# Expert results scattered to (choice, token) rows, and combinations that load plain rows

## The chip, the cores and the metric

The kernel runs on one core of a Trainium2 chip. The metric is device time in microseconds (us), the median of several executions. One core has TensorE (PE in the rows; its weight loads are PEld), VectorE (DVE), ScalarE (ACT), GpSimd (POOL) and SyncE (SP). SP and ACT issue plain DMAs from their queues; POOL issues the indirect ones, whose row numbers stand in SBUF.

## The reference

The program is two layers on 8 batches of 512 tokens, 128 channels each (4096 tokens, 32 tiles of 128). In each layer a mixture of experts stands between an attention-like part and the residual stream. What matters here is the mixture:

```python
logits = x @ gate_w                               # x: normed tokens [4096, 128], 8 experts
mult, sel = _sparse_mixer_routing(logits)         # two choices per token, one weight each
w = jnp.sum(mult[:, :, None] * (sel[:, :, None] == jnp.arange(E)), axis=1)
h = silu(einsum('th,ehf->etf', x, w1)) * einsum('th,ehf->etf', x, w3)      # f = 512
out = einsum('etf,efh,te->th', h, w2, w)
```

In the end each token's row becomes its residual row plus the weighted outputs of its two chosen experts. Before this the first layer has a chunked scan (stage `scan_layer` takes the sum and then scans), behind it the second has causal attention between two gated mixings (`gated_attention_gated`).

## The kernel before, in words

The stages follow one another, with a barrier between blocks: route(0), experts(0), scan layer, route(1), experts(1), attention.

**route** ranks the tokens by expert, so that every choice of a token gets a slot. An expert's slots are padded to whole spans of 256 (SPAN is 2 tiles), 39 spans in all (SPANS). A matmul into `INV` inverts this: `TOKEN[p, s]` is the token that sits in row p of slot tile s; empty slots name token 2048. `SLOT[j][p, t]` is the slot of choice j of token 128 t + p.

**run_experts** loops over the 39 spans. POOL issues two indirect DMAs for each (one for each tile), which gather 128 token rows of `XS` into `XB` (4 buffers). PE turns the rows (`turn_x`, line 652), does the up projections, silu on ACT, the product on DVE, and the down projection. ACT copies the result to `Y` (4 buffers), and SP stores it to the slots' own rows of `YS`, in slot order (line 542). DVE also splits the next span's weights into a high part (the CAST of line 564) and a low part (the TENSOR_TENSOR of line 566). `turn_x(i + 1)` stands in PE's program in iteration i, between the first half of the gates and the rest:

```python
for i in range(SPANS):                       # POOL
    some_wait(pool, x_turned, i - IN + 1)    # IN = 4
    for t in range(SPAN):
        nc.gpsimd.indirect_dma_start(XB[:, i % IN, t, :], None, XS, ...TOKEN[:, at:at + 1]...)
```

**combine** is used by both later stages. For each batch of 4 tiles POOL issues 8 indirect DMAs (tile by tile, choice by choice, line 718), which gather the expert rows of the batch's tokens from `YS` into `GB` (two batches' room); DVE adds them with their weights to X (`first_half` line 732, `second_half` line 742), and signals `added`.

In the **scan layer** POOL's program is: the gathers of batch 0, half of batch 1, then for each batch the layernorm's statistics (`ln.finish`, lines 250 to 269, and line 1025) and the gathers of the batch two later. In the middle of `ln.finish` ACT makes a guess of the root (lines 239 and 241); ACT's own order has that ahead of the exponential of `EDT` (line 986). In the **attention** POOL begins with the gathers of four batches; DVE's program waits for the load of `FW` first, then sums batch 0. There SP's queue feeds every attention step with loads and stores of `qk_scratch` and `max_scratch`.

Of the kernel before, what the change touches and what calls it, by code (L numbers as in the profile page):

```python
# [8 lines left out]
F32 = mybir.dt.float32  # L9
# [11 lines left out]
P = 128  # L21
# [31 lines left out]
for _name, _width in (("ident", P), ("before", P), ("ones", P), ("rev", TILES * E), ("newexp", E * TILES),  # L53
                      ("tile0", SPANS), ("iota", P), ("token", CHOICES), ("cos", S), ("sin", S), ("newchunk", S)):
    CONST[_name] = slice(_at, _at + _width)
    _at += _width
# [4 lines left out]
def constant_table():  # L61
# [12 lines left out]
    c[:, CONST["token"]] = p[:, None] + P * (np.arange(CHOICES) // 2)[None, :] - MIDDLE  # L74
# [29 lines left out]
def build_macaron(nc, x, consts, gate_w, w1, w3, w2, vecs, conv_diag, in_proj, head_mix, out_proj, ffn_w, w_qkv, head_rows, w_o, masks, out):  # L104
    with ExitStack() as ctx:
# [7 lines left out]
        SLOT = [sb(f"SLOT{j}", [P, TILES], U32) for j in range(2)]  # L113
# [5 lines left out]
        YS = nc.dram_tensor("ys_scratch", (SLOT_TILES * P, D), F32).ap()  # L119
# [158 lines left out]
        def experts(k):  # L278
# [4 lines left out]
            with ExitStack() as inner:  # L283
                loaded = {s: sem(f"{n}{s}_loaded") for s in ("table", "gate", "w13", "w2", "rest")} if k == 0 else None
                EID = sb(n + "EID", [1, SPANS], I32, inner)
                TOKEN = sb(n + "TOKEN", [P, SLOT_TILES], U32, inner)
                t8 = lambda s: sb(n + s, [P, TILES, E], F32, inner)
# [3 lines left out]
                route(k, n, loaded, EID, TOKEN, AL, NUM, PR, M, exp_done)  # L291
                run_experts(n, EID, TOKEN, AL, NUM, PR, M)

        def route(k, n, loaded, EID, TOKEN, AL, NUM, PR, M, exp_done):

            with ExitStack() as c:
# [25 lines left out]
                INV = ps(n + "INV", [P, SLOT_TILES], F32, c)  # L322
# [14 lines left out]
                with nc.Block() as block:  # L337
# [24 lines left out]
                    def _(dve):  # L362
# [85 lines left out]
                        ch.link(nc.vector.tensor_scalar(TOKEN[:], INV[:], float(MIDDLE), None, ALU.add))  # L448

                    @block.scalar  # L450
                    def _(act):
# [15 lines left out]
                        act.wait_ge(slots_ready, 1)  # L467
                        for j in range(2):
                            nc.scalar.activation(SLOT[j][:], SLOTF[:, :, j], ACT.Copy)

                    @block.tensor
                    def _(pe):
# [29 lines left out]
                        for t in range(TILES):  # L502
                            if t % TPART == 0:
                                pe.wait_ge(rows_ready, 2 * (t // TPART + 1))
                            for j in range(2):
                                last = nc.tensor.matmul(INV[:], ROW1[:, t, :, j], TILEX[:, t, :, j],
                                                        start=(t + j == 0), stop=(t + j == TILES))
                        last.then_inc(inverse_done, 1)

        def run_experts(n, EID, TOKEN, AL, NUM, PR, M):  # L510
            IN = OUT = 4
            with ExitStack() as c:
# [5 lines left out]
                Y = sb(n + "Y", [P, OUT, SPAN, D], F32, c)  # L518
                KEEP = sb(n + "KEEP", [P, TILES, E], F32, c)
# [8 lines left out]
                 weight_link) = (sem(n + s) for s in (  # L528
                    "x_turned", "high_ready", "low_ready", "w_high", "w_ready", "g_done", "silu_done", "u_done", "h_ready", "y_done",
                    "y_ready", "weight_link"))  # L530
                ys_t = YS.rearrange("(i p) d -> p i d", p=P)
# [5 lines left out]
                with nc.Block() as block:  # L537
                    @block.sync
                    def _(sp):
                        for i in range(SPANS):  # L540
                            sp.wait_ge(y_ready, i + 1)
                            sp.dma_start(ys_t[:, i * SPAN:(i + 1) * SPAN, :], Y[:, i % OUT]).then_inc(rows_out[i % OUT], 16)
                        for u in range(OUT):
                            sp.wait_ge(rows_out[u], 16 * len(range(u, SPANS, OUT)))

                    @block.gpsimd
                    def _(pool):

                        for i in range(SPANS):
                            some_wait(pool, x_turned, i - IN + 1)  # L550
                            for t in range(SPAN):
# [3 lines left out]
                                    bass.IndirectOffsetOnAxis(ap=TOKEN[:, at:at + 1], axis=0)).then_inc(rows_in[i % IN], 16)  # L555

                    @block.vector
                    def _(dve):
# [42 lines left out]

                        weights(0)
                        low_x(0)
                        for i in range(SPANS):
                            if i + 1 < SPANS:
                                weights(i + 1)
                            hidden(i, 0)
# [7 lines left out]
                    def _(act):  # L615
# [87 lines left out]
        def combine(n, c):  # L703
# [5 lines left out]
            fetched = [sem(f"{n}fetched{u}") for u in range(BUF)]  # L709
# [1343 lines left out]
```

## Time and profile before

| | us |
|---|---|
| median of 3 runs | 1200.58 |
| all runs | 1195.17, 1200.58, 1200.86 |
| profiled execution | 1200.07 |
| its span, first to last instruction | 1198.1 |
| PE busy in it | 985.3 (82%) |
| DVE busy | 817.4 (68%) |
| ACT busy | 572.5 (48%) |
| POOL busy | 438.5 (37%) |

The span is the time between the first and the last instruction that the profile saw; 1.97 us of the execution lie around it. Busy shares are means over stages that have different limits, so they say little on what a change in one stage is worth.

### The profile page before, as it was taken

What the parts mean: (1) busy time and instruction counts of PE and PEld (TensorE: products, weight loads), DVE (VectorE), ACT (ScalarE), POOL (GpSimd) and SP (SyncE); (2) the same over time, 40 slices, a digit from 0 to 9 for tenths busy, and PEclk for the clock granted to TensorE, in tenths of its full rate; (3) what the DMA queues carried; (4) which work ended last, traced back from release to release, by engine and by line L of the source; (5) the groups of instructions that cost most, each with busy time, mean ns of one, the idle gap of its engine ahead of it and who ended that gap; (6) DMA issues with size and microseconds to landing.
All of it is one profiled execution on the core that took longest, in us unless ns stands there. A gap on an engine that the chain in (4) does not pass through costs nothing. (4 is left out here: it accounts for less than half of the span.)

```text
span 1198.1 us, 20284 instructions
## 1 busy us (share of the span) xinstructions
PE 985.3 (82%) x6587; PEld 738.0 (62%) x6620; DVE 817.4 (68%) x1652; ACT 572.5 (48%) x1142; POOL 438.5 (37%) x922
## 2 busy tenths in 40 slices
PE   4469999982587863799999746899999898999986
PEld 4369999981234432799999723555555554555555
DVE  6668777752698967677777465876767675776736
ACT  1023333332577861233333353456656565665674
POOL 0064444407777320644443076242534403021111
PEclk9999999995888985799999968999999998999998
DMA  9312222212111000122222135434344242434202
GB/s 293 104 45 54 54 56 55 54 33 64 32 41 42 21 27 10 47 56 54 58 54 54 37 114 140 122 91 129 88 127 140 75 118 77 131 86 132 80 2 71
DMA packets 86519, 91.98 MB, mean 77 GB/s; under 512 B 20624, under 2 KB 57616, under 8 KB 86352
## 3 DMA queue, kind: packets, MB, share of 16 engines
q1 hardware_dynamic: 76248, 70.18, 20.0%
q0 software_dynamic: 9088, 18.63, 6.8%
q10 hardware_dynamic: 1080, 1.87, 0.5%
q8 instruction: 55, 0.90, 0.3%
q14 instruction: 48, 0.39, 0.1%
HBM read 61.01 MB, written 30.67 MB: 77 GB/s over the span
## 5 line engine op out<-in xcount | busy, mean ns | idle before, releaser
L553 POOL DMA_INDIRECT m_XB<-xs_scratch,m_TOKEN x156 | 168.3, 1079 | 283.7 <-PE m_xp L652 147.9
L1573 ACT ACTIVATE a_PT<-a_scoret 128x512 f32<-128x512 f32 x320 | 185.5, 602 | 158.1 <-PE a_scoret L1762 121.7
L1355 DVE TENSOR_REDUCE a_RAW<-a_score 128x4 f32<-128x1024 f32 x128 | 154.9, 1215 | 101.0 <-remote 63.4
L626 ACT ACTIVATE m_G<-m_gp 128x512 f32<-128x512 f32 x156 | 93.6, 600 | 149.4 <-PE m_gp L665 148.2
L581 DVE TENSOR_TENSOR m_H<-m_up,m_G 128x512 f32<-128x512 f32 x156 | 107.3, 688 | 82.5 <-issue 71.8
L718 POOL DMA_INDIRECT c_GB<-ys_scratch,SLOT x128 | 126.4, 988 | 101.1 <-issue 34.8
L1749 PE MATMUL a_score<-a_KPAD,a_Q 128*128 128x512 f32 x320 | 147.3, 466 | 11.0 <-DMA a_KPAD<-qk_scratch 6.8
L1762 PE MATMUL a_scoret<-a_QPAD,a_K 128*128 128x512 f32 x320 | 151.0, 473 | 3.4 <-ACT a_PT L1573 2.7
L682 PE MATMUL m_yp<-W,m_H 128*128 x1248 | 152.2, 275 | 1.9 <-DVE m_H L581 1.9
L682 PEld LDWEIGHTS m_yp<-W,m_H 128*128 128x128 f32 x1248 | 146.2, 192 | 2.2 <-issue 2.2
L193 POOL TENSOR_TENSOR a_ln_m<-a_ln_ST 128x4 f32<-128x4 f32 x20 | 4.2, 208 | 275.2 <-DVE a_ln_ST L162 275.2
L661 PE MATMUL m_up<-m_XH,m_WC 128*128 128x256 f32 x312 | 101.1, 324 | 0.0
L566 DVE TENSOR_TENSOR m_WC<-WS,m_WC 128x1024 fp32r<-128x1024 f32 x78 | 95.6, 1225 | 2.7
L665 PE MATMUL m_gp<-m_XL,m_WC 128*128 128x256 f32 x312 | 90.4, 290 | 0.6 <-DVE m_XL L574 0.4
L661 PE MATMUL m_gp<-m_XH,m_WC 128*128 128x256 f32 x312 | 89.6, 287 | 0.9 <-ACT m_XH L621 0.9
L662 PE MATMUL m_gp<-m_XH,m_WC 128*128 128x256 f32 x312 | 89.3, 286 | 0.0
L665 PE MATMUL m_up<-m_XL,m_WC 128*128 128x256 f32 x312 | 88.7, 284 | 0.0
L662 PE MATMUL m_up<-m_XH,m_WC 128*128 128x256 f32 x312 | 88.7, 284 | 0.0
L1762 PEld LDWEIGHTS a_scoret<-a_QPAD,a_K 128*128 128x128 f32 x320 | 60.7, 190 | 28.5 <-ACT a_PT L1573 15.0
L1778 PE MATMUL a_ctxp<-a_PT,a_V 128*32 128x512 f32 (+3 forms) x1024 | 77.3, 443 | 0.0
L632 ACT ACTIVATE m_Y<-m_yp 128x256 f32<-128x256 f32 x78 | 30.0, 384 | 96.8 <-PE m_yp L682 96.8
L1749 PEld LDWEIGHTS a_score<-a_KPAD,a_Q 128*128 128x128 f32 x320 | 61.6, 194 | 20.9 <-DMA a_KPAD<-qk_scratch 13.3
(347 smaller groups left out, 2084.1 us busy)
## 6 DMA issues: line engine op xcount, KB each, us to landing
ys_scratch<-m_Y SPq DMA_DIRECT2D x78, 128.0 KB, 1.8
a_Q<-qk_scratch SPq DMA_DIRECT2D x32, 256.0 KB
a_K<-qk_scratch SPq DMA_DIRECT2D x31, 256.0 KB
qk_scratch<-a_HI SPq DMA_DIRECT2D x28, 256.0 KB, 3.4
a_KPAD<-qk_scratch SPq DMA_DIRECT2D x126, 48.0 KB
a_QPAD<-qk_scratch SPq DMA_DIRECT2D x124, 48.0 KB
WS<-in_w_dram SPq DMA_DIRECT2D x2, 2048.0 KB, 13.0
qk_scratch<-a_LO SPq DMA_DIRECT2D x14, 256.0 KB, 3.8
```

The lines of the kernel that those rows point to most:

```text
L553: nc.gpsimd.indirect_dma_start(XB[:, i % IN, t, :], None, XS, bass.IndirectOffsetOnAxis(ap=TOKEN[:, at:at + 1], axis=0)).then_inc(rows_in[ ...
L566: nc.vector.tensor_tensor(WC[:, i % 2:i % 2 + 1, L1:L3 + 1], whole, WC[:, i % 2:i % 2 + 1, G1:G3 + 1].bitcast(F32), ALU.subtract).then_inc ...
L581: nc.vector.tensor_tensor(H[:, i % 2, half, :], up[half][:], G[:, half, :], ALU.mult).then_inc(h_ready, 1)
L661: nc.tensor.matmul(part, WC[:, i % 2, high, rows], x_high, start=True, stop=False)
L662: nc.tensor.matmul(part, WC[:, i % 2, low, rows], x_high, start=False, stop=False)
L665: last = nc.tensor.matmul(part, WC[:, i % 2, high, rows], x_low, start=False, stop=True)
L682: last = nc.tensor.matmul(yp[i % 2][:, t * D:(t + 1) * D], H[:, i % 2, f // 2, at:at + P], W2[:, bass.ds(expert, 1), f, :], start=(f == 0) ...
L718: nc.gpsimd.indirect_dma_start(GB[:, at, :], None, YS, bass.IndirectOffsetOnAxis(ap=SLOT[j][:, t:t + 1], axis=0)).then_inc(fetched[at], 16)
L1355: nc.vector.tensor_reduce(out.rearrange("p o j -> p (o j)"), read, axis=AX.XY, op=ALU.max).then_inc(max_done, 1)
L1573: nc.scalar.activation(PT[:, s % 2, u, :], scoret[u % 2][:], ACT.Exp, scale=SCALE).then_inc(exp_done, 1)
L1749: last = nc.tensor.matmul(bank, Q[:, s % 2, qt * P:(qt + 1) * P], KPAD[:, s % 2, :, kb * P:(kb + 1) * P], start=True, stop=(qt != kb))
L1762: last = nc.tensor.matmul(scoret[u % 2][:], K[:, s % 2, kb * P:(kb + 1) * P], QPAD[:, s % 2, :, qt * P:(qt + 1) * P], start=True, stop=(qt ...
```

## The change

`YS` gets 8192 rows ahead of its slots: row j x 4096 + t is for choice j of token t, and behind them every slot has a spare row of its own. route writes two inverses instead of one (`INV[0]`, `INV[1]`, one for each choice), from which `TOKEN` and, in the experts' stage, `PLACE` are made: the row of `YS` to which each slot's result goes. The constants number the tokens so that no number is zero. POOL stores the results with two indirect DMAs for each span, which scatter rows of `Y` by `PLACE`; the scatter of span i - 6 stands ahead of the gathers of span i (BEHIND is 6), the last six spans' scatters at the end. SP stores nothing there now. The combinations have no indirect DMA: SP loads a batch with two plain DMAs, one for each choice, of 512 rows each. ACT no longer copies the slots.

```diff
-                ch.link(nc.vector.tensor_scalar(TOKEN[:], INV[:], float(MIDDLE), None, ALU.add))
+                ch.link(nc.vector.tensor_copy(SECOND[:], INV[1][:]))
+                ch.link(nc.vector.tensor_tensor(SIGNED[:], INV[0][:], SECOND[:], ALU.add))
+                ch.link(nc.vector.scalar_tensor_tensor(out=LESS[:], in0=SIGNED[:], scalar=0.0, in1=SIGNED[:],
+                                                       op0=ALU.is_gt, op1=ALU.subtract))
+                ch.link(nc.vector.tensor_scalar(TOKEN[:], LESS[:], -1.0, float(MIDDLE), ALU.mult, ALU.add))
...
-                        for i in range(SPANS):
-                            sp.wait_ge(y_ready, i + 1)
-                            sp.dma_start(ys_t[:, i * SPAN:(i + 1) * SPAN, :], Y[:, i % OUT]).then_inc(rows_out[i % OUT], 16)
...
+                        def scatter(i):
+                            pool.wait_ge(y_ready, i + 1)
+                            for t in range(SPAN):
+                                at = i * SPAN + t
+                                nc.gpsimd.indirect_dma_start(
+                                    YS, bass.IndirectOffsetOnAxis(ap=PLACE[:, at:at + 1], axis=0),
+                                    Y[:, i % OUT, t, :], None).then_inc(rows_out[i % OUT], 16)
 
                         for i in range(SPANS):
+                            if i == BEHIND:
+                                pool.wait_ge(placed, 1)
+                            if i >= BEHIND:
+                                scatter(i - BEHIND)
                             some_wait(pool, x_turned, i - IN + 1)
...
+                        for i in range(SPANS - BEHIND, SPANS):
+                            scatter(i)
...
+                        def places_of_slots():          # DVE, in span 0; six small instructions
...
+                            nc.vector.tensor_tensor(PLACE[:], FAR[:], SPARE, ALU.add).then_inc(placed, 1)
...
-                            some_wait(act, rows_out[i % OUT], 16 * (i // OUT))
+                            some_wait(act, rows_out[i % OUT], 16 * SPAN * (i // OUT))
...
-            def on_pool(pool, b, tiles=range(TPB)):
-                for u in tiles:
-                    some_wait(pool, added, (b - 2) * TPB + u + 1)
-                    for j in range(2):
-                        t, at = b * TPB + u, (b % 2 * TPB + u) * 2 + j
-                        nc.gpsimd.indirect_dma_start(
-                            GB[:, at, :], None, YS,
-                            bass.IndirectOffsetOnAxis(ap=SLOT[j][:, t:t + 1], axis=0)).then_inc(fetched[at], 16)
+            def load(eng, b):
+                some_wait(eng, added, (b - 1) * TPB)
+                for j in range(2):
+                    rows = slice(j * T + b * S, j * T + (b + 1) * S)
+                    eng.dma_start(by_choice[:, b % 2, :, j, :],
+                                  YS[rows, :].rearrange("(t p) d -> p t d", p=P)).then_inc(fetched[b % 2 * 2 + j], 16)
```

The first place is POOL's program from the start of the first experts' stage to the statistics of the scan layer (`m_XB` is the gather of tokens, `c_GB` that of the combination, `s_ln` the statistics). Before:

```order
L546 UNCONDITIONAL_BRANCH
L553 DMA m_XB<-xs_scratch,m_TOKEN 128x128 x78
L537 UNCONDITIONAL_BRANCH
L1014 UNCONDITIONAL_BRANCH
L718 DMA c_GB<-ys_scratch,SLOT 128x128 x12
L250 ISA
```

and now, the pair of gathers and the pair of scatters alternating 33 times where the three dots stand:

```order
L551 UNCONDITIONAL_BRANCH
L569 DMA m_XB<-xs_scratch,m_TOKEN 128x128 x12
L557 DMA ys_scratch<-m_Y,m_PLACE 18176x128 x2
L569 DMA m_XB<-xs_scratch,m_TOKEN 128x128 x2
...
L557 DMA ys_scratch<-m_Y,m_PLACE 18176x128 x12
L545 UNCONDITIONAL_BRANCH
L1049 UNCONDITIONAL_BRANCH
L251 ISA
```

78 indirect DMAs of this stage have become 156, and the 12 that stood ahead of the first statistics are gone.

The second place is SP's program at the same boundary: the stores of the experts, then the scan layer's weights (`s_CONVD` to `s_OUTP`) and the stores of its normed rows (`xs_scratch<-s_XF`). Before:

```order
L542 DMA ys_scratch<-m_Y 128x2x128 x39
L537 UNCONDITIONAL_BRANCH
L794 UNCONDITIONAL_BRANCH
L796 DMA s_CONVD<-in_conv_diag_dram 128x512
L797 DMA s_INP<-in_in_proj_dram 128x512
L798 DMA s_MIX<-in_head_mix_dram 128x128
L799 DMA s_OUTP<-in_out_proj_dram 128x128
L803 DMA xs_scratch<-s_XF 128x4x128 x8
```

and now:

```order
L823 UNCONDITIONAL_BRANCH
L748 DMA c_GB<-ys_scratch 128x4x128 x4
L827 DMA s_CONVD<-in_conv_diag_dram 128x512
L828 DMA s_INP<-in_in_proj_dram 128x512
L829 DMA s_MIX<-in_head_mix_dram 128x128
L830 DMA s_OUTP<-in_out_proj_dram 128x128
L748 DMA c_GB<-ys_scratch 128x4x128 x6
L838 DMA xs_scratch<-s_XF 128x4x128
L748 DMA c_GB<-ys_scratch 128x4x128 x2
```

The first two batches' loads stand ahead of the weights, the others between the stores.

The third place is SP's program at the start of the attention (`FW`, `a_W`, `a_PT` (the masks) and `a_WO` are loaded there, `head_rows` are written to `qk_scratch`). Before:

```order
L1231 DMA FW<-in_ffn_w_dram 128x384
L1233 DMA a_W<-in_w_qkv_dram 128x384
L1233 DMA a_PT<-in_masks_dram 128x1152
L1233 DMA a_WO<-in_w_o_dram 128x128
L1236 DMA qk_scratch<-in_head_rows_dram 16x4096 x4
L1195 DMA qk_scratch<-a_HI 4x8x512 x2
```

and now:

```order
L748 DMA c_GB<-ys_scratch 128x4x128 x4
L1261 DMA FW<-in_ffn_w_dram 128x384
L1263 DMA a_W<-in_w_qkv_dram 128x384
L1263 DMA a_PT<-in_masks_dram 128x1152
L1263 DMA a_WO<-in_w_o_dram 128x128
L1266 DMA qk_scratch<-in_head_rows_dram 16x4096 x4
L748 DMA c_GB<-ys_scratch 128x4x128 x4
L1223 DMA qk_scratch<-a_HI 4x8x512 x2
```

Four loads of 256 KB stand ahead of `FW`, and four more behind the head rows. Further on, the loads of batch 4 stand between the loads of attention step 1 and the first store to `max_scratch`, and those of batches 5 to 7 at the end of SP's second step of batches 0 to 2.

## Rows read from the trace of the kernel before

**Rows 1.** experts(0): us; busy PE, PEld, DVE, ACT, POOL; clock, DMA share, GB/s.

```profile
65.70:269.20 203.50, 194.38 (x1638) 192.90 (x1638) 142.53 (x207) 73.08 (x157) 84.64 (x78) 1.00 0.22 52
```

**Rows 2.** The page, part 5: POOL's token gathers, both expert stages.

```profile
L553 POOL DMA_INDIRECT m_XB<-xs_scratch,m_TOKEN x156 | 168.3, 1079 | 283.7 <-PE m_xp L652 147.9
```

**Rows 3.** One span of experts(0) in order of time: start, duration, instruction, idle before.

```profile
127.79 0.38 PE L652 MATMUL m_xp<-CT,m_XB 128*128 128x128 f32 x2
128.10 0.69 DVE L564 CAST m_WC<-WS 128x1024 fp32r x1
128.44 1.16 POOL L553 DMA_INDIRECT m_XB<-xs_scratch,m_TOKEN  x1 [2.46 <-PE m_xp L652]
128.83 1.23 DVE L566 TENSOR_TENSOR m_WC<-WS,m_WC 128x1024 fp32r<-128x1024 f32 x1
...
132.66 0.38 PE L652 MATMUL m_xp<-CT,m_XB 128*128 128x128 f32 x2
```

**Rows 4.** Groups on POOL, 65.7 to 87.5 us: its first 16 gathers.

```profile
L553 POOL DMA_INDIRECT m_XB<-xs_scratch,m_TOKEN x16 | 17.1, 1069 | 69.9 <-POOLq L337 65.3 <-issue 4.6
```

**Rows 5.** In order of time, 80 to 89 us: DVE and POOL.

```profile
80.29 1.23 DVE L566 TENSOR_TENSOR m_WC<-WS,m_WC 128x1024 fp32r<-128x1024 f32 x1
80.71 1.62 POOL L553 DMA_INDIRECT m_XB<-xs_scratch,m_TOKEN  x1 [0.30 <-issue]
82.64 0.94 POOL L553 DMA_INDIRECT m_XB<-xs_scratch,m_TOKEN  x1 [0.30 <-issue]
...
88.83 1.02 POOL L553 DMA_INDIRECT m_XB<-xs_scratch,m_TOKEN  x1 [1.40 <-PE m_xp L652]
```

**Rows 6.** DMA issues: KB of each and median us to landing.

```profile
ys_scratch<-m_Y SPq DMA_DIRECT2D x78, 128.0 KB, 1.8
m_XB<-xs_scratch,m_TOKEN POOLq DMA_INDIRECT x156, 2.7
X<-in_x_dram SPq DMA_DIRECT2D x4, 512.0 KB, 6.2
s_CONVD<-in_conv_diag_dram SPq DMA_DIRECT2D x1, 256.0 KB, 2.6
```

**Rows 7.** The end of experts(0) and the start of the next block, in order of time.

```profile
266.48 0.38 ACT L632 ACTIVATE m_Y<-m_yp 128x256 f32<-128x256 f32 x1 [3.30 <-PE m_yp L682]
269.23 0.34 SPq L796 DMA_DIRECT2D s_CONVD<-in_conv_diag_dram  x1
```

**Rows 8.** DVE at the end of route(0).

```profile
64.27 0.24 DVE L448 TENSOR_SCALAR m_TOKEN<-m_INV 128x78 uint32<-128x78 f32 x1
```

**Rows 9.** The scan layer's first two batches, in order of time.

```profile
281.58 0.87 DVE L234 BATCH_NORM_STATS2 s_ln_ST<-X 128x6 f32<-128x128 f32 x4
...
284.66 0.22 POOL L250 TENSOR_TENSOR s_ln_m<-s_ln_ST 128x4 f32<-128x4 f32 x1
...
302.95 1.02 PE L1088 MATMUL s_pdt<-s_XC,s_INP 128*128 128x512 f32 x2
...
304.21 0.22 POOL L250 TENSOR_TENSOR s_ln_m<-s_ln_ST 128x4 f32<-128x4 f32 x1
...
307.39 0.67 ACT L986 ACTIVATE s_EDT<-s_pdt,VEC 128x512 f32<-128x512 f32 x1
```

**Rows 10.** POOL's wait for statistics later in the scan layer.

```profile
336.80 0.49 POOL L250 TENSOR_TENSOR s_ln_m<-s_ln_ST 128x8 f32<-128x8 f32 x1 [0.56 <-DVE s_ln_ST L234]
```

**Rows 11.** The start of the attention, in order of time.

```profile
686.74 0.35 SPq L1231 DMA_DIRECT2D FW<-in_ffn_w_dram  x1
...
698.77 0.35 DVE L742 SCALAR_TENSOR_TENSOR X<-c_GB,WT,c_ACC 128x128 f32<-128x128 f32 x1 [0.23 <-DMA c_GB<-ys_scratch,SLOT]
...
703.73 1.65 ACT L1518 ACTIVATE a_XN<-X,a_ln_mr,a_ln_v 128x128 f32<-128x128 f32 x4 [4.34 <-DVE a_ln_mr L190]
```

**Rows 12.** SP's queue in the attention's first steps.

```profile
741.96 1.62 SPq L1207 DMA_DIRECT2D a_KPAD<-qk_scratch  x4
744.11 0.34 SPq L1256 DMA_DIRECT2D max_scratch<-a_MXT  x1
```

More of the change, by code:

```diff
@@ L290, in experts, with route @@
                 exp_done = sem(n + "exp_done")
-                route(k, n, loaded, EID, TOKEN, AL, NUM, PR, M, exp_done)
-                run_experts(n, EID, TOKEN, AL, NUM, PR, M)
-        def route(k, n, loaded, EID, TOKEN, AL, NUM, PR, M, exp_done):
+                route(k, n, loaded, EID, (TOKEN, SIGNED, LESS, SECOND), AL, NUM, PR, M, exp_done)
+                run_experts(n, EID, (TOKEN, SIGNED, LESS, SECOND), AL, NUM, PR, M)
+        def route(k, n, loaded, EID, places, AL, NUM, PR, M, exp_done):
+            TOKEN, SIGNED, LESS, SECOND = places
             with ExitStack() as c:
@@ L321, in route @@
                 RK = ps(n + "RK", [P, 2, TILES, E], F32, c)
-                INV = ps(n + "INV", [P, SLOT_TILES], F32, c)
+                INV = [ps(f"{n}INV{j}", [P, SLOT_TILES], F32, c) for j in range(2)]
                 (xn_ready, turned, xt_ready, logits_done, num_ready, choice_ready, ranks_done, route_link,
@@ L505, in _, with run_experts @@
                             for j in range(2):
-                                last = nc.tensor.matmul(INV[:], ROW1[:, t, :, j], TILEX[:, t, :, j],
-                                                        start=(t + j == 0), stop=(t + j == TILES))
+                                last = nc.tensor.matmul(INV[j][:], ROW1[:, t, :, j], TILEX[:, t, :, j],
+                                                        start=(t == 0), stop=(t == TILES - 1))
                         last.then_inc(inverse_done, 1)
-        def run_experts(n, EID, TOKEN, AL, NUM, PR, M):
+        def run_experts(n, EID, places, AL, NUM, PR, M):
+            TOKEN, SIGNED, LESS, SECOND = places
             IN = OUT = 4
@@ L518, in run_experts @@
                 Y = sb(n + "Y", [P, OUT, SPAN, D], F32, c)
+                PLACE = sb(n + "PLACE", [P, SLOT_TILES], U32, c)
+                FAR, USED = (sb(n + s, [P, SLOT_TILES], F32, c) for s in ("FAR", "USED"))
+                SPARE = CT[:, CONST["spare"]]
+                BEHIND = 6
                 KEEP = sb(n + "KEEP", [P, TILES, E], F32, c)
@@ L747, in x_ready @@
                 dve.wait_ge(added, b * TPB + TPB)
[L749 removed]
+            return load, on_vector, x_ready, GB, (first_half, second_half)
         def scan_layer(combine_n):
@@ L800, in _ @@
                         sp.wait_ge(weights_in, 64)
+                        for r in range(2, 4):
+                            load_sums(sp, r)
                         for d in range(B):
+                            if d + 4 < B:
+                                load_sums(sp, d + 4)
                             sp.wait_ge(xf_ready, (d + 1) * TPB)
@@ L1015, in _ @@
                     def _(pool):
-                        gather(pool, 0)
-                        gather(pool, 1, range(2))
                         def body(b, h, a, c):
@@ L1026, in body @@
                                                         ALU.add).then_inc(r1_ready, 1)
-                                if c == 0:
-                                    gather(pool, 1, range(2, TPB))
-                                if c + 2 < B:
-                                    gather(pool, c + 2)
                             elif b is not None:
@@ L1230, in _ @@
                     def _(sp):
+                        for r in range(2):
+                            load_sums(sp, r)
                         sp.dma_start(FW[:], ffn_w).then_inc(fw_in, 16)
@@ L1265, in load_rows @@
                                              by_head[j]).then_inc(scoret_in[s % 2], 16)
+                        for r in range(2, 4):
+                            load_sums(sp, r)
                         sp.wait_ge(rows_in, 64)
@@ L1286, in _ @@
                                 load_score(sp, s + 3)
+                            if g == 1 and b + 5 < B:
+                                load_sums(sp, b + 5)
                             if g == 0 and b + 1 < B:
@@ L1697, in _ @@
                     def _(pool):
-                        for b in range(4):
-                            gather(pool, b)
                         ln.finish(pool, nc.gpsimd, 1, 1)
-                        gather(pool, 4)
                         pool.wait_ge(xn0_ready, 2 * TPB)
```

46 lines of the change are left out of this document (27 added, 19 removed).

## The prediction

> **What bounds the kernel now.** I read the busy shares by stage first. In the first experts' stage PE is busy 194.38 of 203.50 us, at a full granted clock, and POOL 84.64 [rows 1]: PE is the bound there. Then the groups on POOL: it stood idle 147.9 us over both expert stages, waiting until PE had turned a tile and so freed its buffer [rows 2]. One span in order of time says the same. PE turns a span's two tiles at 127.79 and the next span's at 132.66, so the period is 4.87 us, and POOL, which needs 2.71 of them (1.079 for a mean gather and 0.30 of issue, twice), waits 2.46 [rows 2, 3]. Outside the experts the combinations wait for POOL's gathers: the first statistics of the scan layer start at 281.58, 12.35 after its block began at 269.23 [rows 7, 9], and in the attention the last sum of batch 0 waits on a gather [rows 11]. So the question is whether POOL, off the path today, can take two more indirect DMAs in each span, and what the combinations get back for that.
>
> **The price of four indirect DMAs in a span.** An undisturbed gather takes 0.94 and 0.30 of issue, 1.24 together [rows 5]. No indirect store is in the trace; the nearest row is this gather, with the same count of rows and bytes and its row numbers in SBUF too, so I price a scatter alike. Four make 4.98 us. That is already more than PE's 4.87.
>
> It is the lower end, because DVE gets in the way. A gather that started at 80.71, inside a TENSOR_TENSOR that ran from 80.29 to 81.52, took 1.62: it ended 0.81 after that operation's end [rows 5]. One that started at 128.44, inside a CAST that ended at 128.79, took 1.16 and again ended 0.81 behind it [rows 3]. These two operations split the weights once in each span. When POOL runs without a pause, its first 16 gathers take 17.1 us and 0.30 of issue each, 5.48 for four [rows 4]. I take 5.5 for a span. Bounds: 4.98 if nothing is ever held up, and 6.0 if both operations hit a DMA each time. (Of a DMA that starts right at the head of one, 0.94 becomes 0.69 + 0.81 = 1.50 or 1.23 + 0.81 = 2.04, which adds 0.56 and 1.10, 6.64 in all for the worst of phases; half of both is 5.81. I put the upper end between, at 6.0, since the 16 gathers of rows 4 lie at the mean and not at the worst.)
>
> The Trainium skill ("SBUF — State Buffer", section "Who interferes with whom") says that a cast in the two-port mode locks GpSimd out, while a tensor_tensor with two SBUF inputs contends only with GpSimd's reads and is inferred not to hold up descriptor generation. The gather at 80.71 went against the second half: it was held through the whole rest of such an operation. By the page's rule only the CAST would count, which makes a rival below.
>
> **What the lack of time does.** PE turns span i when its tiles have landed, 2.7 us after issue [rows 6]. In both kernels POOL starts by gathering spans 0 to 5, which buys a lead. Behind these 12 gathers, at 82.64 [rows 5], the new program has the two scatters of span 0 and then the gathers of span 6. At 1.375 each the second gather starts 3 x 1.375 later, at 86.8, and lands at 89.5. PE wants span 6 two periods after span 4's turning, which started at 88.2 (POOL's gather at 88.83 was let go by it; the pair of 127.79 and 128.44 shows 0.65 from the one to the other) [rows 3, 5]: 97.9. The lead is 8.4 us. From there POOL loses 5.5 - 4.87 = 0.63 in each of 32 spans (7 to 38), 20.2 us; the lead runs out after 13 spans, about span 19, and the last span's tiles come 11.8 us late. PE behind them has nothing else to do, so the stage ends 11.8 us later, 23.6 in both layers. The same working gives 0 for 4.98 (3.5 lost, lead 8.8), 1.9 a layer for 5.2, 18.3 for 5.7 and 28.1 for 6.0. Queued behind POOL's waits there are only its own DMAs. The wait for `y_ready` costs nothing at BEHIND 6: those results are four spans older than the gathers next to them.
>
> **The edges of the experts' stage.** Before, the last `Y` was ready at 266.86 and the next block began at 269.23, one store of 1.8 us later and some barrier [rows 6, 7]. Now the last two scatters follow each other on POOL: 1.24 until the second starts and 2.7 until it lands, against 1.8: +2.1 a layer, +4.2. In route three more linked DVE operations of the size of the old one, 0.24 [rows 8], stand ahead of `TOKEN`: +0.75 a layer, +1.5 in both. The six small ones in span 0 are of that size too, 1.5 us; DVE is busy 142.53 of 203.50 [rows 1], so I put them at nothing, and at 1.5 a layer if PE waited through all of them. The stores that SP no longer issues were on no path.
>
> **What the scan layer gets back.** Its first batch needs two loads of 256 KB; such a load takes 2.6 us [rows 6]. With the second issued 0.35 behind the first, and the sums of four tiles after them, the statistics start some 5.4 us after the block's start instead of 12.35: -6.9. POOL's `ln.finish` then started at 284.66, though the statistics had ended at 282.45, because two gathers stood ahead of it: -2.2. The second `finish` started at 304.21 behind eight gathers of batch 2. ACT, held in it, began `EDT` at 307.39, though PE had `pdt` at 303.97: -3.4 [rows 9]. Later POOL waits for DVE there (0.56 ahead of 336.80) [rows 10], and the gathers were hidden, so nothing more. Sum -12.5; without the last half of that wait -10.4, and with 1 us from faster landings -13.5. The four weights' loads stand behind the new ones, and PE needs them after the norm: covered.
>
> **What the attention gets back.** DVE waits for `FW`, which now stands behind four loads of 256 KB. As 1 MB issued by the same queue landed 6.2 us after its issues began (two of 512 KB each) [rows 6], `FW` comes 6.3 after the start at 686.74, and the sums of batch 0 end at about 9.9 instead of 12.4 (699.12) [rows 11]: -2.5, between 0 and -4.3 (ACT's idle time ahead of its normalisation at 703.73 [rows 11] is 4.34, and more can't be had). Against it stands SP's queue. The loads of batch 4 go into the place between loads that end at 743.58 and the store at 744.11 [rows 12]: two issues of 0.35 to 0.45 in 0.53 us of room, and half a megabyte ahead of that store: +1, between 0 and 3. The other batches' loads lie in longer gaps. Net -1.5.
>
> **The sum.** +23.6 +4.2 +1.5 -12.5 -1.5 = +15.3. The profiled execution took 1200.07 (1198.1 of span and 1.97 around it), so 1215.4, about 1216 from the median of 1200.58. Faster or slower by 0.5%, 6 us, is about what can be told from no change.
>
> **Rivals.**
> (1) POOL keeps up, because a scatter is cheaper than a gather or phases settle where DVE hits nothing: 4.98 to 5.15 a span, and PE stays the bound. Without the 23.6 it is 1200.07 - 8.3 = 1192, faster than before. It decides at a period of 5.27, where the delay, 4.15 a layer, eats the 8.3. For it: many gathers take exactly 0.94; against it: 5.48 measured over 16.
> (2) Only the CAST holds POOL. It adds about half of 0.56 to 4.98, 5.2 to 5.25, and the time is 1195 to 1199. For it stands the skill's page named above, against it the gather of 1.62.
> (3) A scatter is dearer than a gather, or two of four DMAs are held each time: 6.0 a span, 28.1 us a layer, 1248. For it: a POOL that never waits meets each CAST and TENSOR_TENSOR, and PE goes slower in the stretch of rows 4, so there are fewer of them in a microsecond. Against it: as PE is slowed, DVE's splits come more rarely too.
> (4) The change does its work on the experts as forecast but the combinations gain little, since their plain loads collide with the stage's own: half of 12.5 and all of 1.5 lost, 1223.
>
> **How the numbers follow.** The forecast, 5.35 to 5.7 a span (1206 to 1228 by the sum), with rival 4 inside it: 0.58. Rival 1: 0.15. Rival 2: 0.08. Rival 3: 0.19. The range for 8 in 10 leaves out the lower half of rival 1 and the upper half of rival 3: 1193 to 1242. The forecast's own is 1206 to 1228. Faster takes rival 1 and a little of rival 2: 0.18. Within 0.5%: the rest of rival 2 and the forecast's low edge: 0.13. Slower: 0.69.
>
> **What would show it.** In the new profile POOL runs its DMAs of the experts' stages with nothing but issue between them, no wait on PE's turning from span 6 on, and 5.5 us from one pair of gathers to the next; PE waits for `XB` from about span 19 on, and the experts' block is 14 us longer (11.8 + 2.1). The scan layer's first statistics come 5.4 us after its block's start, and `EDT` 12 us earlier than before counted from there. A POOL that still waits for PE in late spans refutes the forecast for rival 1 or 2; scatters longer than the gathers beside them speak for rival 3; first statistics later than 9 us, for rival 4.

## The result, and the profile after

The changed kernel takes 1226.82 us (median of 4 runs, 1225.66 to 1230.63), the kernel before 1197.88 beside it: a ratio of 1.0258, 95% interval 1.0225 to 1.0292. It is slower, as forecast: 28.9 us more than the kernel before, where the forecast had 15.3, and 11 us above its 1216. The two profiled spans are 1198.1 and 1223.4 us. Cut at the first token gather of each experts' stage and at the first DMA of SP in the block behind it, they differ so:

| stretch | before | after | difference | forecast |
|---|---|---|---|---|
| to the first gather | 65.75 | 66.62 | +0.87 | +0.75 |
| experts(0) | 203.48 | 229.28 | +25.80 | +13.9 |
| scan layer and route(1) | 213.84 | 197.17 | -16.67 | -11.75 |
| experts(1) | 203.67 | 229.47 | +25.80 | +13.9 |
| attention | 511.36 | 500.86 | -10.50 | -1.5 |

So the change loses 51.6 us with the experts and wins 27.2 us in the two combinations. Each of the two sides is about twice what the forecast had.

This is one pair of profiles, 25.3 us apart where the medians are 28.9 apart, and the row of the attention is the least sure of the five. The variants below leave the changed attention as it is, and in ten profiles with it, this one among them, the stage took 498.4 to 507.1 us. The control at the end of the experiments has the attention of the kernel before, and there it took 505.70 and not 511.36. If the other four rows stand, the medians leave 6.9 us for the attention's gain and not 10.5; that is an estimate. The scan layer and route(1) took 196.2 to 198.0 in the same ten profiles.

First the experts. Busy time in experts(0) after, columns as in [rows 1]:

```profile
66.60:295.90 229.30, 199.46 (x1638) 194.76 (x1638) 144.87 (x213) 74.56 (x157) 175.56 (x156) 0.99 0.18 46
```

PE's work is nearly what it was, but it now fills 199 of 229 us and not 194 of 203, while POOL went from 84.64 us with 78 instructions to 175.56 with 156. The groups on POOL in this stage:

```profile
L557 POOL DMA_INDIRECT ys_scratch<-m_Y,m_PLACE x78 | 90.3, 1157 | 25.4 <-issue 22.2 <-ACT m_Y L662 3.1
L569 POOL DMA_INDIRECT m_XB<-xs_scratch,m_TOKEN x78 | 85.3, 1093 | 89.6 <-POOLq L340 66.2 <-issue 22.8 <-PE m_xp L682 0.6
```

The wait for PE, 147.9 over both stages in [rows 2], is down to 0.6 in this one: POOL runs back to back, a scatter costs about what a gather costs, and what is left of idle time is issue. From the gather of span 6 at 86.19 to that of span 38 at 270.00 it needs 5.74 us a span. On PE's side, the first turning of tiles that waits for gathered rows, behind that of the stage's first span, is that of span 17:

```profile
154.44 0.44 PE L682 MATMUL m_xp<-CT,m_XB 128*128 128x128 f32 x2 [0.92 <-DMA m_XB<-xs_scratch,m_TOKEN]
```

From there to span 36 PE waits so in 14 of 20 spans, 0.2 to 2.1 us each. One span of POOL in order of time shows why four DMAs of 1.24 take 5.74 and more:

```profile
226.92 1.16 POOL L557 DMA_INDIRECT ys_scratch<-m_Y,m_PLACE  x1 [0.30 <-issue]
227.27 0.69 DVE L582 CAST m_WC<-WS 128x1024 fp32r x1
228.00 1.23 DVE L584 TENSOR_TENSOR m_WC<-WS,m_WC 128x1024 fp32r<-128x1024 f32 x1
228.39 1.70 POOL L557 DMA_INDIRECT ys_scratch<-m_Y,m_PLACE  x1 [0.31 <-issue]
230.40 0.99 POOL L569 DMA_INDIRECT m_XB<-xs_scratch,m_TOKEN  x1 [0.30 <-issue]
231.69 0.96 POOL L569 DMA_INDIRECT m_XB<-xs_scratch,m_TOKEN  x1 [0.30 <-issue]
```

The second scatter starts inside the TENSOR_TENSOR and ends 0.86 behind that operation's end, like the gather of 1.62 in [rows 5]. The end of the stage, in order of time:

```profile
288.11 0.38 ACT L662 ACTIVATE m_Y<-m_yp 128x256 f32<-128x256 f32 x1 [3.31 <-PE m_yp L712]
288.77 0.97 POOL L557 DMA_INDIRECT ys_scratch<-m_Y,m_PLACE  x1 [1.45 <-ACT m_Y L662]
290.04 0.96 POOL L557 DMA_INDIRECT ys_scratch<-m_Y,m_PLACE  x1 [0.30 <-issue]
295.90 2.03 SPq L748 DMA_DIRECT2D c_GB<-ys_scratch  x4
```

The last `Y` is ready at 288.49 and the next block begins 7.4 us later; it was 2.4 in [rows 7]. The trace has the last scatter landed 2.2 us after its issue, so some 3.7 us at the end are not the transfer. In the second layer the next block begins 8.0 us behind the last `Y`, where it was 3.0.

Now the gains. The scan layer's first batches, counted from the block's start at 295.90 (answers to [rows 9]):

```profile
301.32 0.87 DVE L235 BATCH_NORM_STATS2 s_ln_ST<-X 128x6 f32<-128x128 f32 x4
302.28 0.20 POOL L251 TENSOR_TENSOR s_ln_m<-s_ln_ST 128x4 f32<-128x4 f32 x1 [11.27 <-DVE s_ln_ST L235]
...
313.75 0.20 POOL L251 TENSOR_TENSOR s_ln_m<-s_ln_ST 128x4 f32<-128x4 f32 x1 [7.00 <-DVE s_ln_ST L235]
...
321.83 0.69 ACT L1021 ACTIVATE s_EDT<-s_pdt,VEC 128x512 f32<-128x512 f32 x1 [1.96 <-PE s_pdt L1116]
```

The first statistics start 5.42 after the block's start (12.35 before), and POOL now waits for them. Counted from the block's start, `EDT` starts at 25.93, where it was 38.16. In the attention, whose block starts at 722.54:

```profile
732.81 0.87 DVE L163 BATCH_NORM_STATS2 a_ln_ST<-X 128x6 f32<-128x128 f32 x4
...
737.11 1.65 ACT L1553 ACTIVATE a_XN<-X,a_ln_mr,a_ln_v 128x128 f32<-128x128 f32 x4 [1.94 <-DVE a_ln_mr L191]
...
740.28 0.87 DVE L163 BATCH_NORM_STATS2 a_ln_ST<-X 128x6 f32<-128x128 f32 x4
...
774.52 1.02 SPq L748 DMA_DIRECT2D c_GB<-ys_scratch  x2
775.59 0.50 SPq L1286 DMA_DIRECT2D max_scratch<-a_MXT  x1
```

ACT normalises batch 0 14.57 after the start (16.99 in [rows 11]); the first store to `max_scratch` comes at 53.05 (57.37 in [rows 12]), right behind the loads of batch 4. The statistics of batch 1 stood there before:

```profile
709.64 0.87 DVE L162 BATCH_NORM_STATS2 a_ln_ST<-X 128x6 f32<-128x128 f32 x4
```

That is 22.90 after its block's start; now it is 17.74.

### The profile page after: what moved, and what is told of

Read it like the earlier page. It is cut to its first block and busy times, and to the rows that moved or that the text cites. A ratio compares the mean times of both kernels' runs of the same rounds, so it can differ in the third digit from the quotient of the medians.

```text
span 1223.4 us, 20282 instructions
## 1 busy us (share of the span) xinstructions
PE 987.5 (81%) x6587; PEld 737.5 (60%) x6620; DVE 821.5 (67%) x1670; ACT 575.2 (47%) x1138; POOL 491.4 (40%) x950
## 5 line engine op out<-in xcount | busy, mean ns | idle before, releaser
L569 POOL DMA_INDIRECT m_XB<-xs_scratch,m_TOKEN x156 | 172.4, 1105 | 156.3 <-POOLq L340 109.4
L557 POOL DMA_INDIRECT ys_scratch<-m_Y,m_PLACE x156 | 176.9, 1134 | 52.2 <-issue 45.1
```

What stands on the lines that cost most here:

```text
L557: nc.gpsimd.indirect_dma_start(YS, bass.IndirectOffsetOnAxis(ap=PLACE[:, at:at + 1], axis=0), Y[:, i % OUT, t, :], None).then_inc(rows_out ...
```

## The experiments

Times are medians beside runs of the kernel before on the same chip, which gave 1195.8 to 1196.4 in these comparisons. "Period" is POOL's time for a span, from the first gather of span 6 to that of span 38 divided by 32. In six stages whose experts' code is that of the changed kernel (two each in its own profile and in those of the two runs with dead gathers below) it was 5.65 to 5.87, and the stage took 226.6 to 232.8; smaller differences than these say nothing.

**One side alone.** The results are stored by SP in slot order again; the combinations read plain rows, of the wrong tokens.

```diff
+                        for i in range(SPANS):                        # on SP
+                            sp.wait_ge(y_ready, i + 1)
+                            sp.dma_start(ys_t[:, i * SPAN:(i + 1) * SPAN, :], Y[:, i % OUT]).then_inc(rows_out[i % OUT], 16)
...
                         for i in range(SPANS):                        # on POOL
-                            if i == BEHIND:
-                                pool.wait_ge(placed, 1)
-                            if i >= BEHIND:
-                                scatter(i - BEHIND)
...
-                        for i in range(SPANS - BEHIND, SPANS):
-                            scatter(i)
```

> The changed kernel with the experts' results stored by SP in slot order, as before, and no scatter; the combinations load plain rows as changed, so they add up rows of the wrong tokens. POOL has two indirect DMAs a span again. If POOL's rate is what lengthens the experts' stages, both go back from 229.3 to about 203.5 us, and what is left is the change's gain in the scan layer and the attention: 1226.8 - 51.5 = 1175 (1170 to 1181). Rival, the stages are longer for another reason that stays (the longer route, the six small DVE operations, the moved loads): they stay above 215 each and the time above 1195.

Measured: 1173.28, 0.9804 of before (0.9736 to 0.9872). The experts' stages are 203.41 and 203.84. So the whole loss hangs on the scatters on POOL, and the gains are worth some 2% by themselves. The DVE operations were the same in this run, and the stores from SP's queue landed in 1.8 us (median) as in the kernel before. The Trainium skill ("SBUF — State Buffer", "Who interferes with whom") says that a DMA held up by a DVE operation is one whose descriptors GpSimd makes, and that it goes away on a hardware queue; this run agrees.

**What holds POOL up.** Three kernels leave out the CAST, the TENSOR_TENSOR, or both, behind the first two spans:

```diff
-                            nc.vector.tensor_copy(WC[..., G1:G3 + 1], whole).then_inc(w_high, 1)
+                            if i < 2:
+                                nc.vector.tensor_copy(WC[..., G1:G3 + 1], whole).then_inc(w_high, 1)
...
-                            nc.vector.tensor_tensor(WC[..., L1:L3 + 1], whole, WC[..., G1:G3 + 1].bitcast(F32), ...)
+                            if i < 2:
+                                nc.vector.tensor_tensor(WC[..., L1:L3 + 1], whole, WC[..., G1:G3 + 1].bitcast(F32), ...)
```

Without both:

> The changed kernel with neither CAST nor TENSOR_TENSOR of the weights behind the first two spans; PE goes on with those two spans' weights, so the numbers of later spans are of the wrong expert. If DVE's two operations are what lifts POOL's four DMAs from 4.98 to the 5.74 us seen, the period falls to 5.0 to 5.1, POOL loses at most 7 us, the lead of 8.4 covers it, and each experts' stage is 203.5 plus the longer end of 4.9: 1226.8 - 41 = 1186. Rival, the scatters themselves or the landing of the gathers are dearer beside each other: the period stays near 5.7 and the time above 1215.

Without the TENSOR_TENSOR:

> The changed kernel without the TENSOR_TENSOR of the weights behind the first two spans (their low part stays that of those spans, so the products are less exact); the CAST stays. My theory, each operation holds a DMA in proportion to its length and the longer one weighs more: the period is 5.1 to 5.25, the tiles come late by at most 3 us a layer, 1186 to 1193. By the Trainium skill's page on SBUF ('SBUF — State Buffer', 'Who interferes with whom') the CAST alone holds GpSimd's descriptors up: the period stays 5.7, the time 1227.

Without the CAST:

> The changed kernel without the CAST behind the first two spans (the high part stays that of those spans, so the numbers are of the wrong expert); the TENSOR_TENSOR stays. My theory: the TENSOR_TENSOR is the larger part of the hold-up, the period is 5.4 to 5.6, the tiles come 9 to 15 us late in each layer: 1204 to 1216. By the page's rule a tensor_tensor does not hold descriptors up: the period falls to 5.0, 1186.

| on DVE | period, layers 0 and 1 | experts(0), experts(1) | time |
|---|---|---|---|
| both (changed kernel) | 5.74, 5.75 | 229.3, 229.5 | 1226.8 |
| CAST and TENSOR_TENSOR left out | 5.15, 5.15 | 208.9, 209.2 | 1183.5 |
| CAST alone | 5.42, 5.42 | 218.0, 218.3 | 1205.5 |
| TENSOR_TENSOR alone | 5.61, 5.69 | 224.3, 228.2 | 1222.5 (1216.9 and 1228.2) |

The scatters on POOL in experts(0), with neither:

```profile
L557 POOL DMA_INDIRECT ys_scratch<-m_Y,m_PLACE x78 | 77.2, 990 | 26.7 <-issue 22.9 <-ACT m_Y L663 3.7
```

with the CAST alone:

```profile
L557 POOL DMA_INDIRECT ys_scratch<-m_Y,m_PLACE x78 | 82.6, 1059 | 26.4 <-issue 22.5 <-ACT m_Y L665 3.9
```

and with the TENSOR_TENSOR alone:

```profile
L557 POOL DMA_INDIRECT ys_scratch<-m_Y,m_PLACE x78 | 87.3, 1119 | 26.3 <-issue 21.9 <-ACT m_Y L663 4.4
```

The mean of a scatter goes from 990 ns to 1059, 1119 and, with both, 1157. So both operations hold POOL up, the longer one more, and without them PE hardly waits for tiles (behind the first span only once in experts(0), 0.93 us at span 37): the stage is then 203.5 and a longer end. The CAST alone held more than I expected (5.42, not 5.1 to 5.25, and 1205.5, not 1186 to 1193), and the TENSOR_TENSOR alone a little more (1222.5, not 1204 to 1216). The Trainium skill ("SBUF — State Buffer", "Who interferes with whom") infers that a tensor_tensor with two SBUF inputs does not hold up GpSimd's descriptor generation; these runs disagree, since it adds 0.46 to 0.54 us to the period by itself. What the same section says of a cast, that it can lock GpSimd out, agrees: the CAST adds 0.27.

**Shorter pieces.** Whether DVE's time or the length of one operation counts:

```diff
+                            for h in range(4):
+                                piece = slice(h * FF // 4, (h + 1) * FF // 4)
+                                nc.vector.tensor_copy(WC[..., G1:G3 + 1, piece], whole[:, :, :, piece]).then_inc(w_high, 1)
...                             # and four TENSOR_TENSORs likewise
```

> The changed kernel with the CAST and the TENSOR_TENSOR of the weights each in four pieces of a quarter of the columns; all is computed. The period was 5.15 us without both, 5.42 with the CAST alone, 5.61 to 5.69 with the TENSOR_TENSOR alone, 5.75 with both. If a DMA is held only until the operation in progress ends, the hold-up goes down with the length of a piece, to a quarter to a third of 0.6: a period of 5.3 to 5.4, tiles 5 to 8 us late in place of 20, 1196 to 1204. Rival, POOL and DVE share by total time, whatever the lengths: the period stays 5.7 and the time 1225 to 1230.

Measured: 1198.18 (1.0022, 1.0005 to 1.0040), periods 5.32 and 5.34. Nothing is left out, DVE is busy longer (157.94 us in experts(0) for 144.87), and two thirds of the hold-up are gone: a DMA waits for the operation in progress, not for a share of DVE's time.

**CAST on ACT.** ACT does the CAST, DVE the TENSOR_TENSOR in four pieces (the lines for the pieces are left out here):

```diff
+                        def cast(i):                                # ACT, ahead of silu(i - 1, 0)
+                            some_wait(act, u_done, 2 * (i - 1))
+                            nc.scalar.activation(WC[..., G1:G3 + 1], WS[:, bass.ds(expert_of(act, i), 1)], ACT.Copy).then_inc(w_high, 1)
```

> The changed kernel with the CAST of the weights on ACT instead of DVE, and the TENSOR_TENSOR on DVE in four pieces; all is computed. By the hold-up's length only the pieces of the TENSOR_TENSOR are left on DVE: a period of 5.25 to 5.35, tiles 3 to 6 us late, 1190 to 1198. It costs ACT about 1 us of its 4.87 in each span; if its silu comes late by that, PE's own period grows and the time goes above 1205. If the CAST on ACT held POOL too, the period would be 5.4 to 5.5.

Measured: 1193.03 (0.9974, 0.9957 to 0.9992), periods 5.23 and 5.24, stages of 212.3: the time as expected, the period just under the 5.25 to 5.35, and just faster than before.

**The end of the stage.** The last two spans are not scattered but stored plainly by SP:

```diff
+                        for i in range(SPANS - 2, SPANS):            # on SP
+                            sp.wait_ge(y_ready, i + 1)
+                            sp.dma_start(ys_t[:, i * SPAN:(i + 1) * SPAN, :], Y[:, i % OUT]).then_inc(plain_out, 16)
...
-                        for i in range(SPANS - BEHIND, SPANS):
+                        for i in range(SPANS - BEHIND, SPANS - 2):
```

> The changed kernel with the last two spans' results stored by SP to their spare rows instead of scattered (the tokens of these spans lose a choice). The next block begins 5.86 us after the last scatter starts, though it lands within 2.2. If that is POOL's own end (it has to finish what it issued before the block can end), the block now ends when SP's store has landed, about 290.9 in place of 295.9 counted as in the changed kernel: 5 us less in each layer, 1217. Rival, the block's end takes these 3.7 us behind any landing: 1223 to 1227.

POOL's last scatter and the next block's first DMA:

```profile
282.77 0.97 POOL L563 DMA_INDIRECT ys_scratch<-m_Y,m_PLACE  x1 [0.30 <-issue]
...
290.83 1.46 SPq L754 DMA_DIRECT2D c_GB<-ys_scratch  x3
```

Measured: 1222.03. The block begins at 290.83, 2.2 behind the last `Y` in place of 7.4 (2.9 in place of 8.0 in the second layer); experts(0) is 5.05 shorter. In experts(1) only 1.7 was won, since the period happened to be 5.85 there, so the time falls by 4.8 and not by 10. So the longer end hangs on the scatters at POOL's end, and not on waiting for a landing: where they are last, 5.86 us pass from the last one's start to the next block (6.49 in the second layer). What POOL does in that time is not shown.

**Where the gains come from.** POOL issues its 64 gathers of each later stage at the old places, into a buffer that nobody reads:

```diff
+            def on_pool(pool, b, tiles=range(TPB)):
+                for u in tiles:
+                    some_wait(pool, added, (b - 2) * TPB + u + 1)
+                    for j in range(2): ...
+                        some_wait(pool, dead[at], 16 * (turn // SLOTS))       # SLOTS = 4
+                        nc.gpsimd.indirect_dma_start(DEAD[:, at, :], None, YS[0:2 * T, :], ...).then_inc(dead[at], 16)
```

> The changed kernel with the combinations' 64 gathers of each stage put back on POOL at their old places and with their old waits, but into a buffer that nobody reads; the sums use the plain loads. If the gain is POOL being free for the statistics, the scan layer and route(1) lose 10 of the 16.7 us and the attention 8 of the 10.5, what stays is that the first sums are made earlier: 1240 to 1248. Rival, the gain is that the loads land early: the time stays 1226 to 1232.

Measured: 1285.37, but this run says nothing on the question. With four places in the buffer POOL waited for landings, which it does not do before:

```profile
301.70 0.95 POOL L755 DMA_INDIRECT c_DEAD<-ys_scratch,LANE  x1 [1.20 <-DMA c_DEAD<-ys_scratch,LANE]
```

So again with twelve places, and with different rows in each gather:

> As the last run with dead gathers (POOL gathers at its old places in both later stages, into a buffer that nobody reads; the sums use the plain loads), but with twelve places for them instead of four, so that POOL need not wait for a landing, and with the rows of 128 different tokens in each. If the gain is POOL being free for the statistics, the scan layer and route(1) go from 197.2 back to 205 to 210 us and the attention from 500.9 to 507 to 511, with 3 to 9 us kept by the earlier sums: 1238 to 1250. Rival, the gain comes from the loads landing early, whatever POOL does: 197 and 501, 1226 to 1232.

Measured: 1245.51, inside the 1238 to 1250, but not by the shares that I gave. The scan layer and route(1) take 214.38, all of the gain lost (213.84 before); the attention takes 502.4, inside the 498.4 to 507.1 of the changed attention. In the scan layer, whose block starts at 299.28 in this run:

```profile
304.71 0.87 DVE L236 BATCH_NORM_STATS2 s_ln_ST<-X 128x6 f32<-128x128 f32 x4
...
314.82 0.22 POOL L252 TENSOR_TENSOR s_ln_m<-s_ln_ST 128x4 f32<-128x4 f32 x1
...
337.06 0.67 ACT L1039 ACTIVATE s_EDT<-s_pdt,VEC 128x512 f32<-128x512 f32 x1
```

The statistics are there after 5.43 us, as early as in the changed kernel, and POOL comes to them at 15.54, behind its twelve gathers, as before (15.43). So the early sums alone give nothing in the scan layer: its gain is a free POOL. In the attention, from 741.47:

```profile
759.82 0.87 DVE L164 BATCH_NORM_STATS2 a_ln_ST<-X 128x6 f32<-128x128 f32 x4
...
783.14 0.22 POOL L195 TENSOR_TENSOR a_ln_m<-a_ln_ST 128x4 f32<-128x4 f32 x1
```

Here the statistics of batch 1 are at 18.35 (17.74 in the changed kernel, 22.90 before), though POOL comes to them at 41.67, behind its gathers, as late as before (41.55; 35.68 in the changed kernel). So a busy POOL costs the attention nothing that stands out of its spread, and its gain goes with the early sums. No run takes the early sums away alone, so that they are all of it is argued and not shown.

**A longer lead.** First on the changed kernel, then on the version with the CAST on ACT:

```diff
-            IN = OUT = 4
+            IN, OUT = 6, 8
...
-                BEHIND = 6
+                BEHIND = 8
```

> The changed kernel with the longer lead alone (six and eight buffers, eight spans behind; CAST and TENSOR_TENSOR whole on DVE). If POOL's 156 DMAs of 1.44 us, 224 us in a row, are what fills the stage, the order cannot help: POOL stands idle only 2.2 us near the end of the stage now, so at most that much a layer is won: 1222 to 1227. By my prediction's sum, in which the delay is the loss less the lead and the end has a fixed price, 4.4 us a layer are won: 1218.

Measured: 1228.96, stages of 231.2 and 230.1: no gain. The last `Y` of experts(0) was ready at 285.72, 2.8 us earlier than without the longer lead, but POOL started its last scatter at 290.76 and needed 7.0 us behind it. Where POOL's DMAs fill the stage, their order gives nothing.

> The version with the CAST on ACT and the TENSOR_TENSOR in pieces, and besides a longer lead: six buffers for the gathered rows, eight for the results, and the scatters eight spans behind in place of six. Its period of 5.23 loses 11.5 us a layer against a lead of 8.4; two more spans gathered ahead without scatters give up to 4.4 more, so PE never waits. The last scatters of eight spans take POOL until about the last Y. Each experts' stage goes from 212.3 to about 209, 1185 to 1189. Rival: the eight spans of scatters at the end outlast PE by more than the lead gives, 1193 or more.

Measured: 1186.80 (0.9932, 0.9903 to 0.9960), stages of 209.17 and 209.26. POOL in experts(0):

```profile
L557 POOL DMA_INDIRECT ys_scratch<-m_Y,m_PLACE x78 | 78.4, 1005 | 23.9 <-issue 22.5 <-ACT m_Y L664 1.4
L569 POOL DMA_INDIRECT m_XB<-xs_scratch,m_TOKEN x78 | 77.4, 992 | 89.5 <-POOLq L340 66.1 <-issue 22.8 <-PE m_xp L692 0.6
```

The hold-ups are nearly gone (990 ns without any of DVE's operations, 1005 here). This version is faster than both kernels.

**A control.** The same shift of the CAST in the kernel before:

> The kernel before with the CAST of the weights on ACT and the TENSOR_TENSOR in four pieces, nothing else: POOL waits for PE in each span there, so freeing POOL is worth nothing and PE's period stays 4.87: 1194 to 1199, no difference. If the faster version of the changed kernel owed its time to PE or DVE getting on better without the CAST, this one would be faster than before too, by 5 us or more.

Measured: 1193.48 (0.9967, 0.9945 to 0.9988). Its stages are 201.65 and 201.35, 2 us shorter than before, and its POOL waits for PE as ever:

```profile
L553 POOL DMA_INDIRECT m_XB<-xs_scratch,m_TOKEN x78 | 76.2, 976 | 159.7 <-PE m_xp L662 80.1 <-POOLq L337 65.6 <-issue 14.0
```

So about 2.4 us, a quarter of what the last version wins over the kernel before, is not owed to POOL. Neither of my two expectations fits exactly: it is a small gain, where I had none or 5. PE's period is 4.87 in both kernels from span 10 on; the 2 us of a stage were won ahead of that, 0.6 until the first turning and the rest in the first spans, where PE took up to 5.32 us for a span before and at most 4.88 here. What stretched those spans is not shown.

## Why the prediction was right, and where it was not

The direction, the mechanism and the place were right: POOL, off the path before, becomes the bound of the experts' stages because four indirect DMAs and DVE's hold-ups take longer than PE's span. That the time lies in the forecast's own 1206 to 1228 is luck: two misses went against each other. The experts lose 23.8 us more than forecast, which alone would have made it 1240, and the combinations win 13.9 more (some 10 by the medians).

- **The price of four DMAs.** 4.98 was no reachable lower end. Without any split the period is 5.15, for scatters of 0.99 and gathers of 0.98 in turn, where 0.94 was a gather behind gathers. The hold-ups were 0.5 in the forecast and are 0.59. Together 5.74 for 5.5: a small error of the price, but 32 spans and two layers make it large. (Two sums of the forecast are off by a little, and nothing hangs on them: 1.079 and 0.30 twice are 2.76 and not 2.71, and four times 1.24 are 4.96.)
- **The delay.** The working of lead and loss held: 32 x (5.744 - 4.87) - 8.4 = 19.6 a layer, and PE's last turning starts at 276.2 in place of 254.6, 20.7 later than before when the later start of 0.87 is taken off. At 0.87 a span the lead of 8.4 is gone after ten spans, and span 17 is the first that waits. The forecast had 11.8 from its smaller period. That is the step that missed most. What the longer lead showed besides: the lead counts for PE only, and the stage ends with POOL, whose 156 DMAs of 1.44 us run from 66.62 to 291.00.
- **The edges.** Route: 0.75 forecast, 0.87 measured. The end: 2.1 forecast from the landing of two scatters, 5.0 measured, with scatters last on POOL, as the plain end showed.
- **The scan layer.** First statistics at 5.4 forecast, 5.42 measured; `EDT` 12 us earlier forecast, 12.2 measured. "Nothing more" later on was wrong: the scan layer and route(1) together won 16.67, which with 0.87 for route makes 17.5, 5 more than the 12.5. The forecast rested on [rows 10], but of the five later runs of `finish` that still had gathers ahead of them, that is the only one in which POOL waited for its statistics. The other four came straight behind a gather, 1.5, 1.4, 1.4 and 0.7 us behind the end of their statistics, like this one of the kernel before:

```profile
351.21 1.64 DVE L234 BATCH_NORM_STATS2 s_ln_ST<-X 128x6 f32<-128x128 f32 x8
352.76 1.50 POOL L718 DMA_INDIRECT c_GB<-ys_scratch,SLOT  x1 [0.30 <-issue]
354.29 0.21 POOL L250 TENSOR_TENSOR s_ln_m<-s_ln_ST 128x8 f32<-128x8 f32 x1
```

  In the changed kernel POOL waited for the statistics each time and came 0.1 to 0.2 behind them; its `EDT` led by 12.2 us in the first batch and by 17.4 in the fifth and the last. The granted clock rose there too (0.75 to 0.91 in the stretches from 40 to 140 us behind the block's start before, 0.83 to 1.00 after), and what it has of the 5 us is not shown. And the split of the sum was wrong in kind: 6.9 for early sums are worth nothing while POOL is busy, as the dead gathers showed.
- **The attention.** 2.5 for batch 0 was right (2.4). The step stopped there: batch 1 came 5.2 earlier, and nothing was counted for it or for what follows. SP's queue cost nothing that shows; the store behind batch 4's loads comes 4.3 earlier than before. Measured were 10.5 for 1.5, of which some 7 stand by the medians.

  How 4.3 us at the first store to `max_scratch` become 10.1 at the last was read from the stores between. The largest step is 2.8 us between the 16th and the 21st store, in which the kernel before had a lower granted clock than the changed kernel and the control. In this order: before, after, control (a clock of 1.00 is 2.4 GHz all through).

```profile
939.13:1011.36 72.23, 66.85 (x413) 38.07 (x420) 44.02 (x82) 42.61 (x86) 20.84 (x104) 0.95 0.31 88
968.24:1037.65 69.41, 63.96 (x406) 37.30 (x406) 44.00 (x82) 41.53 (x85) 20.82 (x104) 0.98 0.32 91
933.42:1001.25 67.83, 63.22 (x417) 36.73 (x412) 44.05 (x82) 42.21 (x86) 20.80 (x104) 1.00 0.33 93
```

  Against the control, which has the attention of the kernel before, the changed kernel's lead is 4.1 at the first store and 4.9 at the last. So the growth belongs for the most part to this profile of the kernel before and not to the change.
- **The rivals.** That POOL keeps up is refuted by its period, and becomes true when the splits are gone (1183.5, for the 1192 of that rival, since the gains are larger). That only the CAST holds POOL is refuted by the run with the TENSOR_TENSOR alone. That two of four DMAs are held each time, 6.0 a span, came nearer than I gave it: 5.74 lies about midway.

What stays open is how large the attention's gain is beyond the 4 us at its first store, since its time differs by up to 9 us between profiles with the same attention.

## What to carry to other kernels

An engine that waits in each step is free only until its own work fills the step: add up its new instructions, with issue and hold-ups, against the period of the engine that bounds the stage, and multiply by the steps. An error of 0.24 us a span was 7.8 us a layer here. Where indirect DMAs stand beside long DVE operations, short pieces or another engine give back most of what they lose; and a gather taken off an engine's queue is worth what stood behind it there, not only its own landing.

## What the runs showed of the hardware

- An indirect DMA on POOL waits for the DVE operation in progress, for a TENSOR_TENSOR with both inputs in SBUF as for a CAST: a scatter's means are 990, 1059, 1119 and 1157 ns with neither, the CAST, the TENSOR_TENSOR, and both. With the CAST on ACT, and the TENSOR_TENSOR in pieces, it is 1007.
- A block with indirect DMAs at POOL's end goes on 5.86 us from the start of the last one (6.49 in the second layer), though it lands 2.2 after its issue; 7.0 and 7.7 where POOL had been issuing almost back to back until then (the two versions with the longer lead). With the last DMAs on SP it was 2.2 and 2.9 behind the last result.
